# Expert pairs summed behind token masks, squares on VectorE, Sign on ScalarE, and new engine orders in a two-layer cross-attention and feed-forward kernel

## The chip, the cores and the metric

One Trainium2 chip, 8 cores. Each core computes one row of a batch of 8 with the same program, and the cores exchange nothing. The time is the device time of the slowest core in microseconds.

## The reference, cut to what matters

`x` is 8 x 512 x 256, the context 8 x 64 x 256. Everything is float32.

```python
x = x + xattn0(layernorm(x), ctx, wq, wk, wv, wo, rel_bias)      # 16 heads of 16, softmax with a position bias
x = x + moe(layernorm(x), router_w, router_b, expert_w, expert_b)  # 8 experts, one chosen per token
x = x + xattn1(layernorm(x), ctx, ctx, Wq, bq, Wk, bk, Wv, bv, Wo, bo)
x = x + ffn(layernorm(x), fast_b, w_fc, w_proj, u, v, gate)

# moe:  probs = softmax(xt @ router_w + router_b); gate = max(probs); idx = argmax(probs)
#       y = gate * (xt @ expert_w[idx] + expert_b[idx])
# ffn:  bitlinear(x, w): scale = clip(mean(abs(w), axis=1), 1e-5); tern = clip(round(w / scale), -1, 1)
#       h = bitlinear(x, w_fc) + gate * (x @ v.T @ fast_b.T @ u.T);  r = relu(h);  bitlinear(r * r, w_proj)
```

## The kernel before

A core's 512 tokens are four tiles of 128 rows; two tiles make a chunk `c` of 256 tokens (0 or 1). All of the work is cut into named pieces, `name/c`, and the table `PROGRAMS` lists by hand, for each engine, in which order it runs them. Engines run in order and meet at semaphores; PSUM banks are given to pieces by the table `HOMES`, and a piece waits (`free`) until the earlier tenant of its bank has been read.

The names used below, in the order of the data: `n0` to `n3` are the four layer norms (statistics on VectorE, `rsqrt` as a power on GpSimd, `normalised` on VectorE), `x0` to `x3` the transposes of the normalised rows on TensorE. In attention layer l (0 or 1), `q` is the query product, `m` four products per chunk whose row maxima VectorE takes, `t` transposes these, `s`, `sb` and `z` build the scores in PSUM (`sb` adds the position bias in layer 0, chunk 1), ScalarE's `z` pieces take the exponentials, `w` and `v` are the sums and the weighted sums, `d` and `r` turn the inverse sums around, and `oa`, `ob` are the output products of the two tiles. `g` is the router, `oh` its one-hot choice, `h` the transposed one-hots, `b` the chosen bias, and `ea0` to `eb3` are the expert products: a pair `ep` of experts (512 columns) by a tile (a or b). Each is six matmuls, since both sides are split in a high and a low float16 part (`xh`, `xl`, `ewh`, `ewl`). In the feed-forward, `c0` to `c3` are two hidden blocks each, `l` is the side path of rank 16, and `pa`, `pb` are the output products. `a`, `g0`, `f0`, `g1`, `f1` find powers of two that keep the float16 parts in range; `st` makes the row scales of the ternary weights.

The results of an expert pair leave PSUM on two ways. Pairs 0 and 1 (`gated`) are scaled by ScalarE into a buffer and added up by GpSimd (`add_shares`); pairs 2 and 3 are scaled and added by VectorE. In the feed-forward ScalarE takes relu and a float16 square (`rh`), GpSimd the float32 square `sq` (one of eight is on VectorE, line 1039), and VectorE the low part `rl = sq - rh` (line 1043), for which `pa`, `pb` wait. The rows of the ternary weights are summed on ScalarE (line 680), rounded on ScalarE (lines 689, 697) and clipped on VectorE (line 1012).

Of the kernel before, what the change touches and what calls it, by code (L numbers as in the profile page):

```python
# [17 lines left out]
P = 128  # L18
# [70 lines left out]
SQUARE_ON_DVE = {(3, 1)}  # L89
# [4 lines left out]
for _text in """  # L94
    bl 7 | sa 4 | ka0 2 | x0 1 6 | q0 2 0 | m00 3 5 | m01 4 6 | m02 2 2 | m03 1 7 | t0 6 5 | s0 2715 3624 | g0 2
    w0 3 5 | va0 1 | d0 3 4 | f0 0 | v0 1 6 | r0 7 2 | oa0 0 6 | ob0 7 5 | ka1 3 | x1 7 7 | eb0 1 4 | ea1 6 6
    g 0 4 | ea0 4 3 | eb1 1 7 | h 3 7 | eb2 5 4 | b 0 5 | ea2 2 7 | ea3 1 1 | eb3 3 6 | g1 7 | x2 2 2 | va1 5
    q1 4 1 | m10 7 3 | m11 6 4 | m12 3 7 | m13 6 6 | s1 4032 0713 | t1 6 2 | f1 0 | v1 2 6 | w1 6 3 | d1 5 3
    r1 5 2 | oa1 0 0 | ob1 1 5 | sr 0 | x3 7 5 | l 6 5 | c2 1 5 | c1 7 3 | c3 6 1 | c0 1 7 | pb0 4 1 | pa0 2 7
""".replace("\n", "|").split("|"):  # L100
# [23 lines left out]
    """,
    "dve": """
        n0a/0 bl/0 sa/0 n0b/0 n0c/0 n0a/1 ka0/0 k0/0 q0/0 n0b/1 m02/0 n0c/1 m01/0 m00/0 m03/0 a0/0 va0/0 q0/1 g0/0
        d0/0 m01/1 m02/1 m00/1 m03/1 f0/0 st/0 r0/0 we0/0 oa0/0 ob0/0 n1a/0 n1b/0 n1c/0 ka1/0 d0/1 x1/0 a1/0 we1/0
        g/0 r0/1 g1/0 we2/0 oh/0 ob0/1 oa0/1 n1a/1 gs/0 n1b/1 n1c/1 x1/1 we3/0 g/1 oh/1 gs/1 tf/0 b/0 e2/0 e3/0 n2a/0
        b/1 n2b/0 e2/1 n2c/0 e3/1 n2a/1 n2b/1 n2c/1 va1/0 m11/0 m12/0 m10/0 m13/0 f1/0 m13/1 tg/0 m10/1 m11/1 m12/1
        tw/0 tx/0 d1/0 r1/0 oa1/0 ob1/0 d1/1 n3a/0 n3b/0 n3c/0 r1/1 x3/0 oa1/1 ob1/1 l/0 n3a/1 n3b/1 n3c/1 c0/0 sr/0  # L130
        x3/1 c1/0 l/1 c2/0 c3/0 c0/1 c3/1 c1/1 ya/0 c2/1 yb/0 ya/1 yb/1
    """,
    "pe": """
        bl/0 sa/0 ka0/0 x0/0 q0/0 m00/0 m02/0 m01/0 m03/0 x0/1 t0/0 s0/0 z0/0 q0/1 g0/0 va0/0 w0/0 v0/0 d0/0 f0/0
        m01/1 m02/1 m03/1 m00/1 s0/1 r0/0 t0/1 sb/1 z0/1 oa0/0 ob0/0 ka1/0 w0/1 x1/0 d0/1 v0/1 g1/0 g/0 r0/1 ea0/0
        ob0/1 oa0/1 eb0/0 ea2/0 eb2/0 x1/1 h/0 eb1/0 ea1/0 g/1 ea0/1 b/0 h/1 eb0/1 ea1/1 ea3/0 eb1/1 eb3/0 ea2/1 b/1
        eb2/1 ea3/1 eb3/1 x2/0 va1/0 q1/0 m11/0 x2/1 m10/0 m12/0 m13/0 f1/0 q1/1 t1/0 s1/0 z1/0 m13/1 m10/1 m12/1
# [1326 lines left out]
```

## Time and profile before

| what | value |
|---|---|
| median of 3 runs (lowest, highest) | 128.68 us (128.63, 128.73) |
| the profiled execution's own time | 128.47 us |
| its span on the slowest core (core 0) | 126.7 us |
| TensorE busy | 104.3 us, 82% |
| VectorE busy | 75.5 us, 60% |
| ScalarE busy | 66.8 us, 53% |
| GpSimd busy | 43.4 us, 34% |
| spans of the eight cores | 124.3 to 126.7 us |

The span runs from the first to the last instruction of a core; 1.8 us of the execution lie around it. An engine that is busy for a small share can still be what the others wait for in one stage, so the stages are read one by one.

### The profile page before, as it was taken

The page shows a single profiled execution, that of the slowest core. Times are in us where ns is not written, and L with a number is a line of the kernel's source. Part 1 is how long each engine was busy: PE and PEld are TensorE (multiplying, and loading weights), DVE is VectorE, ACT ScalarE, POOL GpSimd, SP SyncE. Part 2 cuts the span into 40 slices and gives each one's busy share as a digit, 9 for nine tenths or more (in the row PEclk, how much of TensorE's full clock was granted, in tenths as well). Part 3 has the DMA queues.
Part 4 walks back from the last instruction along what each step waited for, and adds up shares of the span by engine and source line. Part 5 has one row for each costly group of instructions (what it writes and reads, how often), then busy time and mean ns, then how long its engine had stood idle before and what let it go on. Part 6 is the DMA issues. An engine that isn't in the chain of part 4 may idle for free. (4 is left out here: it accounts for less than half of the span.)

```text
span 126.7 us, 2171 instructions; the slowest of 8 cores (124.3 to 126.7 us)
## 1 busy us (share of the span) xinstructions
PE 104.3 (82%) x724; PEld 67.5 (53%) x726; DVE 75.5 (60%) x203; ACT 66.8 (53%) x147; POOL 43.4 (34%) x65
## 2 busy tenths in 40 slices
PE   0287876996799969999799998595988789989990
PEld 0275433663476836555344455471545368778880
DVE  0076065015793679947993997887713676665563
ACT  4101167649970969965572002649473313999700
POOL 8625300000000040036649801008950202576860
PEclk9999999999999999999999999999599999999999
DMA  3999999899300000000021000000591000000013
GB/s 49 208 302 308 318 303 341 189 211 315 122 3 0 0 5 0 0 0 0 0 57 31 0 0 3 3 5 0 105 194 33 0 0 5 0 0 5 0 39 126
DMA packets 9262, 10.38 MB, mean 82 GB/s; under 512 B 6460, under 2 KB 7428, under 8 KB 8740
## 3 DMA queue, kind: packets, MB, share of 16 engines
q1 hardware_dynamic: 9156, 10.22, 30.4%
q8 instruction: 6, 0.10, 0.3%
q10 hardware_dynamic: 96, 0.03, 0.1%
q14 instruction: 4, 0.03, 0.1%
HBM read 8.39 MB, written 0.55 MB: 71 GB/s over the span
## 5 line engine op out<-in xcount | busy, mean ns | idle before, releaser
L467 POOL TENSOR_TENSOR rstd<-ve,neghalf 128x2 f32<-128x2 f32 x8 | 5.6, 704 | 60.8 <-DVE ve L855 60.8
L1086 PE MATMUL ps<-ewh,xh 128*128 128x512 f16 x32 | 12.1, 379 | 0.0
L1086 PE MATMUL ps<-ewh,xl 128*128 128x512 f16 x32 | 12.1, 379 | 0.0
L1086 PE MATMUL ps<-ewl,xh 128*128 128x512 f16 x32 | 12.1, 379 | 0.0
L885 DVE TENSOR_REDUCE mx<-ps 128x8 bf16<-128x512 f32 x16 | 10.2, 686 | 3.0 <-PE ps L1086 2.7
L604 ACT ACTIVATE prob<-ps 128x512 f32<-128x512 f32 x16 | 8.4, 601 | 6.4 <-PE ps L1226 6.3
L537 POOL TENSOR_TENSOR ew_s<-prob 128x512 f32<-128x512 f32 x7 | 9.1, 1301 | 4.2 <-ACT prob L711 4.2
L566 ACT ACTIVATE xT<-ps 128x512 f32<-128x512 f32 x4 | 2.4, 598 | 15.1 <-PE ps L1143 15.1
L862 DVE TENSOR_SCALAR xn<-x,mv,rstd 128x256 f32<-128x256 f32 x16 | 6.0, 410 | 4.1 <-POOL rstd L467 4.0
L1086 PE MATMUL ps<-wvo_s,att 128*128 128x256 f32 x32 | 7.9, 389 | 0.5 <-DVE att L899 0.5
L959 DVE SCALAR_TENSOR_TENSOR x<-ps,gse,x 128x256 f32<-128x256 f32 x16 | 6.8, 479 | 2.3 <-PE ps L1086 2.0
L1143 PE MATMUL ps<-con_s,xn 128*128 128x128 f32 x32 | 6.2, 320 | 2.5 <-DVE xn L862 2.5
L1086 PE MATMUL ps<-xT,wq_s 128*128 128x256 f32 x16 | 7.5, 651 | 0.8 <-ACT xT L566 0.8
L1376 PE MATMUL ps<-xl,tfc 128*128 128x256 f16 x32 | 7.9, 273 | 0.0
L1375 PE MATMUL ps<-xh,tfc 128*128 128x256 f16 x32 | 7.9, 272 | 0.0
L1043 DVE TENSOR_TENSOR rl<-ew_s,rh 128x512 f16<-128x512 f32 x8 | 5.5, 691 | 3.9 <-POOL ew_s L537 3.7
L1086 PE MATMUL ps<-kbh,q 128*128 128x512 bf16 x14 | 5.2, 450 | 2.9 <-DVE q L875 1.5
L711 ACT ACTIVATE prob<-ps,cs 128x256 f32<-128x256 f32 x16 | 6.7, 468 | 1.7 <-PE ps L1379 1.7
L1395 PE MATMUL ps<-tpj,rl 128*128 128x256 bf16 x32 | 7.2, 273 | 0.0
L1394 PE MATMUL ps<-tpj,rh 128*128 128x256 bf16 x32 | 7.2, 272 | 0.0
L1086 PEld LDWEIGHTS ps<-wvo_s,att 128*128 128x128 f32 x32 | 5.7, 189 | 2.3 <-issue 1.7
L849 DVE BATCH_NORM_STATS2 st<-x 128x6 f32<-128x256 f32 x8 | 3.0, 418 | 6.5 <-DMA x<-x 6.2
(183 smaller groups left out, 252.2 us busy)
## 6 DMA issues: line engine op xcount, KB each, us to landing
ew_s<-ew SPq DMA_DIRECT2D x2, 1024.0 KB, 9.8
wp_s<-wp SPq DMA_DIRECT2D x1, 1024.0 KB, 14.8
wvo_s<-wvo SPq DMA_DIRECT2D x2, 512.0 KB, 12.3
wfc_s<-wfc SPq DMA_DIRECT2D x1, 1024.0 KB, 14.5
bst<-bias_lines SPq DMA_DIRECT2D x2, 320.0 KB, 6.3
x<-x SPq DMA_DIRECT2D x2, 256.0 KB, 4.6
wkq_s<-wkq SPq DMA_DIRECT2D x1, 512.0 KB, 8.3
out<-x SPq DMA_DIRECT2D x4, 128.0 KB, 1.7
```

The costliest lines, as they stand in the source:

```text
L537: pool.tensor_tensor(sq[:, ms, cols(c)], relu[:, ms, cols(c)], relu[:, ms, cols(c)], ALU.mult).then_inc(sq_ready[j][c], 1)
L604: act.activation(prob[l][:].rearrange("p (m r) t -> p m r t", m=KT)[:, :, r, cols(c)], psum(f"s{l}", c, r)[:].rearrange("p (m t) -> p m t" ...
L711: ins = act.activation(relu[:, m, cols(c)], psum(name, c)[:, h * W:(h + 1) * W], ACT.Relu, scale=cs[:, m:m + 1])
L862: dve.tensor_scalar(xn[n][:, i], xs[n][:, i], mv[n][:, i, 0:1], rstd[n][:, i:i + 1], ALU.subtract, ALU.mult).then_inc(xn_ready[n], 1)
L885: dve.tensor_reduce(dst, src, X, ALU.max).then_inc(emptied(f"m{l}{k}", c)[0], 1)
L959: return dve.scalar_tensor_tensor(xs[2][:, i], psum(expert_piece(ep, ii), c)[:, h * D:(h + 1) * D], gse[:, i, e:e + 1], xs[2][:, i], ALU.m ...
L1086: last = pe.matmul(dst, lhsT, rhs, start=n == 0, stop=n == len(terms) - 1)
L1143: last = pe.transpose(psum(name, c)[:, k * W + ii * P:k * W + (ii + 1) * P], xn[n][:, first_tile(c) + ii, k * P:(k + 1) * P], ident)
L1375: pe.matmul(dst, tfc[:, m, k], xh[3][:, k, cols(c)], start=k == 0, stop=False)
L1376: pe.matmul(dst, tfc[:, m, k], xl[3][:, k, cols(c)], start=False, stop=False)
L1394: pe.matmul(psum(name, c)[:, 0:D], rh[:, m, cs_], tpj[:, :, m], start=m == 0, stop=False)
L1395: last = pe.matmul(psum(name, c)[:, 0:D], rl[:, m, cs_], tpj[:, :, m], start=False, stop=m == FT - 1)
```

## The change

What it does:

- The input is loaded as four tiles, ahead of the constants and the context, and the loads on SyncE's queue stand in another order; the statistics of a tile start when the tile is there.
- Chunk 0's expert pairs 0 and 1 are computed as before. All other pairs are computed in twos: the products of pairs 2p and 2p+1 add up in one PSUM tile, from copies of the input in which a token whose expert isn't in the pair is zero. The masks come from a reduction (`turns`), two small matmuls (`mk`) that spread them over the partitions, and two ScalarE copies; VectorE multiplies (`xm`, `xn`).
- All expert results are added by VectorE; ScalarE's `gated` and GpSimd's `add_shares` are gone.
- All eight squares of the feed-forward are on VectorE.
- The row sums of `w_fc` are one reduction on VectorE in place of eight activations; the clip to -1, 0, 1 is ScalarE's Sign in place of VectorE's min and max.
- The hidden product is split: `c` holds the part that needs only `x3`, `i` the part that needs the side path, and the low parts of `xl` come after all high parts.
- `PROGRAMS` and `HOMES` are new for every engine.

```diff
-SQUARE_ON_DVE = {(3, 1)}
 PROGRAMS = {
     "sp": """
-        lc/0 lo/0 lx/0 ls/0 lk0/0 lx/1 lq0/0 le0/0 le1/0 lp/0 lv0/0 bs/0 lf/0 bm/0 bt/0 lb/0 lk1/0 lr/0 lv1/0 tf/0
+        xa/0 xb/0 lk0/0 xb/1 lc/0 xa/1 lo/0 lq0/0 ls/0 le0/0 bs/0 le1/0 bm/0 bt/0 lr/0 lv0/0 lf/0 lk1/0 lb/0 lv1/0
...
+def masked(ep, c):
+    return c > 0 or ep >= 2
+
+def expert_tile(ep, ii, c):
+    return expert_piece(2 * (ep // 2) if masked(ep, c) else ep, ii)
...
-            def gated(ep):
-                def piece(c):
-                    act.wait_ge(gse_ready, c + 1)
-                    for ii in range(I):
-                        i, name = first_tile(c) + ii, expert_piece(ep, ii)
-                        act.wait_ge(*filled(name, c))
-                        for h in range(2):
-                            e = 2 * ep + h
-                            ins = act.activation(share(e, c)[:, ii], psum(name, c)[:, h * D:(h + 1) * D], ACT.Copy, scale=gse[:, i, e:e + 1])
-                        ins.then_inc(emptied(name, c)[0], 1)
+            def masks(c):
+                act.wait_ge(*filled("mk", c))
+                act.activation(mask[c][:, 0], psum("mk", c)[:, 0:W], ACT.Copy)
+                act.activation(mask[c][:, 1], psum("mk", c)[:, 0:W], ACT.Identity, scale=-1.0,
+                               bias=ones[:, 0:1]).then_inc(emptied("mk", c)[0], 1)
...
+            def masked_x(part):
+                def piece(c):
+                    dst, own, done = ((xmh, xh, xmh_ready), (xml, xl, xml_ready))[part]
+                    dve.wait_ge(*emptied("x1", c))
+                    dve.wait_ge(*emptied("mk", c))
+                    dve.tensor_tensor(dst[:, :, :, cols(c)], bc(own[1][:, :, cols(c)], 1, 2), bc(mask[c], 2, KT),
+                                      ALU.mult).then_inc(done, 1)
...
+            def fc_sums(c):
+                dve.wait_ge(ld_fc, 16)
+                dve.tensor_reduce(sfc[:], wfc_s[:], X, ALU.add, apply_absolute_value=True).then_inc(fc_sums_done, 1)
...
+            def ternary(w, tern, half, rounded, done):
+                def piece(c):
+                    ms = half_of(tern, half)
+                    own = slice(ms[0], ms[-1] + 1)
+                    act.wait_ge(rounded, ms[-1] + 1)
+                    act.activation(tern[:, own], w[:, own], ACT.Sign, bias=minus_magic[:]).then_inc(done, 1)
...
-                    if (j, c) in SQUARE_ON_DVE:
-                        dve.wait_ge(*emptied(f"c{j}", c))
-                        dve.tensor_tensor(sq[:, ms, cols(c)], relu[:, ms, cols(c)], relu[:, ms, cols(c)],
-                                          ALU.mult).then_inc(sq_ready[j][c], 1)
+                    dve.wait_ge(*emptied(f"c{j}", c))
+                    dve.tensor_tensor(sq[:, ms, cols(c)], relu[:, ms, cols(c)], relu[:, ms, cols(c)],
+                                      ALU.mult).then_inc(sq_ready[j][c], 1)
```

The order of TensorE at the start. Of the kernel before, from the keys (`ctx_s,wk_s`) over the first chunk's transposes (`con_s,xn`) and query product (`xT,wq_s`) to the second chunk's query product:

```order
L1086 MATMUL ps<-ctx_s,wk_s 128x64 x4
L1143 MATMUL ps<-con_s,xn 128x128 x4
L1086 MATMUL ps<-xT,wq_s 128x256 x4
L1086 MATMUL ps<-kbh,q 128x512 x4
L1143 MATMUL ps<-con_s,xn 128x128 x4
L1188 MATMUL ps<-identb,mx 128x128 x2
L1206 MATMUL ps<-q,kbs 128x256 x8
L1226 MATMUL ps<-mT,selb 128x256 x8
L1086 MATMUL ps<-xT,wq_s 128x256 x4
```

Of the changed kernel, the same place (`vfb_s` is the side path's small product):

```order
L1079 MATMUL ps<-ctx_s,wk_s 128x64 x4
L1136 MATMUL ps<-con_s,xn 128x128 x8
L1079 MATMUL ps<-xT,wq_s 128x256 x4
L1358 MATMUL ps<-vfb_s 128x16 x2
L1079 MATMUL ps<-xT,wq_s 128x256 x4
L1079 MATMUL ps<-kbh,q 128x512 x4
L1199 MATMUL ps<-q,kbs 128x256 x8
L1181 MATMUL ps<-identb,mx 128x128 x2
```

Both chunks' transposes and query products now stand together, ahead of the products for the maxima.

The order of VectorE where the expert results of chunk 0 are added. Before (`x<-ps,gt,x` is the chosen bias, `x<-ps,gse,x` one expert's half of a PSUM tile):

```order
L1012 TENSOR_SCALAR tfn<-wfc_s 128x1024
L949 SCALAR_TENSOR_TENSOR x<-ps,gt,x 128x256 x2
L952 ISA
L959 SCALAR_TENSOR_TENSOR x<-ps,gse,x 128x256 x8
L978 ISA
L849 BN_STATS st<-x 128x6 x2
```

In the changed kernel, from the masked copies of chunk 0 (`rh<-xh,den` and `rh<-xl,den`: the copies lie in the buffer of `rh`, the masks in that of `den`) to the first expert results:

```order
L866 TENSOR_TENSOR xl<-ps,xh 128x2x256
L951 TENSOR_TENSOR rh<-xh,den 128x4x256
L951 TENSOR_TENSOR rh<-xl,den 128x4x256
L939 RECIPROCAL gt<-zs 128x2
L940 SCALAR_TENSOR_TENSOR gse<-oh,inv,gt 128x16
L943 TENSOR_TENSOR gsq<-gse 128x8
L918 SCALAR_TENSOR_TENSOR lg<-ps,ninv,con_s 128x16
```

The masked copies stand between the low part of `x1/1` and the gates, and behind these rows VectorE adds 20 halves of PSUM tiles where it added 16.

The order of VectorE in the feed-forward. Before, for the hidden blocks, with the only square that it had (`ew_s<-prob`):

```order
L1030 TENSOR_TENSOR t<-ps,t 32x256
L1043 TENSOR_TENSOR rl<-ew_s,rh 128x2x256 x3
L1039 TENSOR_TENSOR ew_s<-prob 128x2x256
L1043 TENSOR_TENSOR rl<-ew_s,rh 128x2x256 x2
L1052 TENSOR_TENSOR x<-ps,srow 128x256
```

In the changed kernel, the first blocks:

```order
L1034 TENSOR_TENSOR ew_s<-prob 128x2x256
L1038 TENSOR_TENSOR rl<-ew_s,rh 128x2x256
L866 TENSOR_TENSOR xl<-ps,xh 128x2x256
L1034 TENSOR_TENSOR ew_s<-prob 128x2x256
L1038 TENSOR_TENSOR rl<-ew_s,rh 128x2x256
```

Each low part has its square in front of it on the same engine now, and GpSimd has none.

## Rows read from the trace of the kernel before

**Rows 1.** The page: busy us and share of the span, by engine

```profile
PE 104.3 (82%) x724; PEld 67.5 (53%) x726; DVE 75.5 (60%) x203; ACT 66.8 (53%) x147; POOL 43.4 (34%) x65
```

**Rows 2.** Stretch, length, busy us of PE, PEld, DVE, ACT, POOL; granted clock, DMA

```profile
0.00:27.30 27.30, 17.77 (x71) 12.24 (x71) 8.66 (x31) 9.81 (x15) 8.25 (x21) 1.00 0.92 249
27.30:48.60 21.30, 18.27 (x170) 11.84 (x169) 13.94 (x41) 16.32 (x40) 1.76 (x2) 1.00 0.25 78
48.60:75.70 27.10, 26.42 (x136) 13.19 (x135) 21.52 (x57) 14.24 (x37) 12.56 (x11) 1.00 0.05 10
75.70:104.50 28.80, 23.15 (x192) 14.64 (x192) 18.63 (x50) 13.85 (x30) 9.25 (x21) 0.94 0.19 38
104.50:122.80 18.30, 17.80 (x159) 15.11 (x157) 11.03 (x23) 12.56 (x27) 11.48 (x10) 1.00 0.01 2
```

**Rows 3.** Timeline: start, length, engine, line, operation, idle time before and releaser

```profile
6.23 0.75 DVE L849 BATCH_NORM_STATS2 st<-x 128x6 f32<-128x256 f32 x2 [6.23 <-DMA x<-x]
...
11.50 3.75 PE L1086 MATMUL ps<-xT,wq_s 128*128 128x256 f32 x8 [0.78 <-ACT xT L566]
16.75 1.86 PE L1086 MATMUL ps<-kbh,q 128*128 128x512 bf16 x4 [1.50 <-DVE q L875]
21.13 2.09 PE L1206 MATMUL ps<-q,kbs 32*128 32x256 f32 x16
23.58 3.75 PE L1086 MATMUL ps<-xT,wq_s 128*128 128x256 f32 x8
34.01 1.15 PE L1206 MATMUL ps<-q,kbs 32*128 32x256 f32 x16 [0.71 <-issue]
...
82.15 1.99 PE L1086 MATMUL ps<-xT,wkq_s 128*128 128x256 f32 x8
```

**Rows 4.** Timeline: the scales, the bias product, the end of the scores, the first expert product

```profile
34.92 0.15 DVE L803 TENSOR_SCALAR amr<-ps 128x4 f32<-128x4 f32 x1
...
35.69 4.83 PE L1214 MATMUL ps<-bst,con_s 128*128 128x160 f32 x16
40.45 0.40 PE L1226 MATMUL ps<-mT,selb 32*128 32x256 bf16 x8
...
48.71 0.38 PE L1086 MATMUL ps<-ewh,xh 128*128 128x512 f16 x1
```

**Rows 5.** Groups: busy us, mean ns of one, idle before them: the expert results' ways

```profile
L959 DVE SCALAR_TENSOR_TENSOR x<-ps,gse,x 128x256 f32<-128x256 f32 x16 | 6.8, 479 | 2.3 <-PE ps L1086 2.0
L651 ACT ACTIVATE num<-ps,gse 128x256 f32<-128x256 f32 x4 | 1.9, 475 | 1.4 <-DVE gse L941 1.4
```

**Rows 6.** Groups: the operations that change engine, and those nearest to the new ones

```profile
L537 POOL TENSOR_TENSOR ew_s<-prob 128x512 f32<-128x512 f32 x7 | 9.1, 1301 | 4.2 <-ACT prob L711 4.2
L1043 DVE TENSOR_TENSOR rl<-ew_s,rh 128x512 f16<-128x512 f32 x8 | 5.5, 691 | 3.9 <-POOL ew_s L537 3.7
L632 ACT ACTIVATE ewh<-ew_s,sc 128x1024 f16<-128x1024 f32 x4 | 4.5, 1155 | 0.0
L680 ACT ACTIVATE tfn<-wfc_s 128x256 bf16<-128x256 f32 x8 | 3.3, 413 | 0.2
L1012 DVE TENSOR_SCALAR tfn<-wfc_s 128x1024 bf16<-128x1024 int16 x2 | 1.5, 760 | 0.0
L1039 DVE TENSOR_TENSOR ew_s<-prob 128x512 f32<-128x512 f32 x1 | 0.7, 683 | 0.0
L736 DVE TENSOR_REDUCE am<-u_s 128x1 f32<-128x128 f32 x1 | 0.3, 276 | 0.0
```

**Rows 7.** The chain that ended last: its last transposes, and its last VectorE part

```profile
108.05 0.63 PE ps L1143 x4
...
122.80 0.43 DVE x L1052
```

**Rows 8.** Span and mean granted TensorE clock of two of the cores

```profile
core 0: 126.7 us, clock 0.985
core 1: 124.3 us, clock 0.996
```

More of the change, by code:

```diff
@@ L128 @@
[L128 to L131, printed above, removed]
+        n0t/0 n0s/0 n0a/0 bl/0 n0t/1 n0b/0 n0s/1 n0a/1 n0c/0 n0b/1 n0c/1 ka0/0 sa/0 q0/0 k0/0 m03/0 m01/0 m00/0 m02/0
@@ L132 @@
+        l/1 c2/0 c0/1 c2/1 c1/1 c3/1 ya/0 yb/0 ya/1 yb/1
     """,
     "pe": """
[L134 to L137, printed above, removed]
@@ L162, in expert_piece, with x2_parts @@
     return f"e{'ab'[ii]}{ep}"
+def masked(ep, c):
+    return c > 0 or ep >= 2
+def expert_tile(ep, ii, c):
+    return expert_piece(2 * (ep // 2) if masked(ep, c) else ep, ii)
+def x2_parts(c):
+    return sum(len({expert_tile(ep, 0, done) for ep in range(E // 2)}) for done in range(c + 1))
 def first_tile(c):
@@ L310, in xattn_ffn @@
         rh, rl = (sb(n, [P, FT, T], F16) for n in ("rh", "rl"))
+        xmh, xml = (rh[:, part * 2 * KT:(part + 1) * 2 * KT].rearrange("p (q k) t -> p q k t", q=2) for part in range(2))
         ld32 = nc.dram_tensor("bias_lines32", (2, NL, NP), F32, kind="Internal").ap()
@@ new lines, in piece @@
+                    i, name = first_tile(c) + ii, expert_piece(ep, ii)
+                    dve.wait_ge(*filled(name, c))
+                    for h in range(2):
+                        gate = gsq[:, i, ep + h:ep + h + 1] if masked(ep, c) else gse[:, i, 2 * ep + h:2 * ep + h + 1]
+                        chain.upto(added[c, ii])
+                        ins = dve.scalar_tensor_tensor(xs[2][:, i], psum(name, c)[:, h * D:(h + 1) * D], gate, xs[2][:, i],
+                                                       ALU.mult, ALU.add)
+                        added[c, ii] = chain.did(ins)
@@ L979, in experts @@
+                    chain.upto(added[c, ii])
+                    dve.engine_nop().then_inc(emptied(name, c)[0], 1)
+                    dve.engine_nop().then_inc(x2_part[ii], 1)
                 return piece
@@ L1003, in row_scales @@
                 link(amax(G_FFN, C_SF, sfc[:]))
-            def ternary(w, tern, half, rounded, done):
-                def piece(c):
-                    ms = half_of(tern, half)
-                    dve.wait_ge(rounded, ms[-1] + 1)
-                    own = slice(ms[0], ms[-1] + 1)
-                    low16 = flat(w[:, own]).bitcast(I16).rearrange("p (n two) -> p n two", two=2)[:, :, 0]
-                    dve.tensor_scalar(flat(tern[:, own]), low16, 1.0, -1.0, ALU.min, ALU.max).then_inc(done, 1)
-                return piece
             def ffn_after():
@@ L1321, in chosen_bias, with masks @@
                 last.then_inc(filled("b", c)[0], 1)
+            def masks(c):
+                free("mk", c)
+                if c == 0:
+                    pe.wait_ge(identb_ready, 1)
+                pe.wait_ge(turns_ready, c + 1)
+                for ii in range(I):
+                    own = turns[:, first_tile(c) + ii, 0:1].broadcast_to([P, P])
+                    last = pe.matmul(psum("mk", c)[:, ii * P:(ii + 1) * P], own, identb[:], start=True, stop=True)
+                last.then_inc(filled("mk", c)[0], 1)
@@ L1335, in piece @@
-                    products(psum(name, c)[:], terms).then_inc(filled(name, c)[0], 1)
+                        own = xmh[:, q, k, cs_] if masked(ep, c) else xh[1][:, k, cs_]
+                        pe.matmul(psum(name, c)[:], own, ewh[:, k, EP[ep]], start=first and k == 0, stop=False)
+                        pe.matmul(psum(name, c)[:], own, ewl[:, k, EP[ep]], start=False, stop=False)
+                    if masked(ep, c):
+                        pe.wait_ge(xml_ready, c + 1)
+                    else:
+                        pe.wait_ge(*emptied("x1", c))
@@ L1336, in experts @@
+                    for k in range(KT):
+                        own = xml[:, q, k, cs_] if masked(ep, c) else xl[1][:, k, cs_]
+                        last = pe.matmul(psum(name, c)[:], own, ewh[:, k, EP[ep]], start=False, stop=last_one and k == KT - 1)
+                    if last_one:
+                        last.then_inc(filled(name, c)[0], 1)
                 return piece
```

215 lines of the change are left out of this document (101 added, 114 removed).

## The prediction, written before the changed kernel was run

> **What bounds the kernel now.** I read the page first: TensorE is busy for 104.3 of 126.7 us and no other engine for more than 60% [rows 1]. So time can come from two places only: TensorE's idle time, and matmuls that run slower than they could. The table by stage says where these are [rows 2]. Up to 27.3 us TensorE is idle for 9.5 us; the next stages leave 3.0, 0.7, 5.7 and 0.5 us. The expert stage (48.6 to 75.7) and the feed-forward (104.5 to 122.8) are full of matmuls; nothing that only frees ScalarE or GpSimd can shorten them.
>
> The timeline of the start shows the second source [rows 3]. Eight passes of the query product take 3.75 us at 11.5 and again at 23.58 us, and 1.99 us for the same shape at 82.15; the score product takes 2.09 us at 21.13 and 1.15 at 34.01. Until about 27.3 us TensorE so runs at the lower of its two levels (1.2 of 2.4 GHz), although the clock column says 1.00 there. Ahead of the change to the full level it had worked almost without a gap from 20.8 us on; the single query product at 11.5, with a gap of 1.5 us behind it, brought no change. And nothing starts before the first half of `x` has landed, at 6.23 us.
>
> **The change, part by part.** I follow TensorE's new order with durations from the rows and ask for each piece which input comes last.
>
> *Start.* The first tile of `x` is now the first load, half as large. The nearest row has 6.23 us for a load issued third; I take 3.5 to 4 us. It gains little by itself: GpSimd has to finish its memsets before the first power (5.3 us). The normalised rows are ready near 7.7 us (chunk 0) and 8.8 (chunk 1), where they were at 9.6 and 18.9. What matters is that both query products now stand side by side: transposes, 3.75 us, a small product, the second product, without a gap from about 9 us. I expect the full level from 13 to 15.5 us on, and the end of `q0/1` near 17 us; it was 27.3.
>
> The lead isn't ten us, since VectorE takes over: four maxima, a cast, two maxima, the scale of the first group, two more maxima. I get the exponentials of chunk 0 at 22.2 us (before 23.7), the scale chain of VectorE (at 34.92 us before [rows 4]) near 24.3, the last maximum at 26.2, the bias product (4.83 us [rows 4]) from 27.4 to 32.3, and the end of the scores at 32.7. Before it was 40.85. The lead is 8.1 us here.
>
> *Up to the experts.* The old order had done other things meanwhile, so part is given back. Behind the scores the chain goes over four exponentials (ScalarE, to 34.9), the weighted sums (35.5), the attention product on VectorE (36.2), `ob0`, `oa0` (38.2), the norm (41.2) and the transposes `x1/0` (42.1). The first expert matmul comes near 45.0 us, at 48.7 before [rows 4], and by then `oa0/1`, `ob0/1` (1.97 us) and `va1` (0.66) are done, which came later; the first is eight passes of 256 columns, as the 1.99 us in [rows 3]. The lead, in TensorE's work, is 3.7 + 1.97 + 0.66 = 6.3 us.
>
> *Expert stage.* The number of expert matmuls is the same: 96 at 0.215 us from start to start. `mk` adds four matmuls, some 0.4 us. What leaves: 16 activations of 475 ns (one of four groups of four in [rows 5]) and eight additions on GpSimd. None of that was on TensorE's way, the stage had 0.7 us of idle time in all; it is worth nothing directly. What comes onto VectorE: four additions of 479 ns [rows 5] and four masked copies of 1024 float16 elements. No row has such a copy. The bounds are 0.69 us, as for 512 float32 elements [rows 6], and 1.28 us (the nearest of 1024 elements, `ewl`'s float32 form); I take 0.7, because all operands have 16 bits, as in the clip of 1024 elements at 760 ns [rows 6]. The reduction of `w_fc` has 2048 elements: from 276 ns for 128 and 691 for 512 [rows 6], about 1.1 ns an element, 2.3 us; it falls between 28 and 31 us, where TensorE is in the bias product. The clips (four of 0.76) leave.
>
> The Trainium skill (VectorE: DVE Perf Modes, "The perf-mode tier table") has `tensor_tensor` of 16-bit operands in SBUF at twice the float32 rate, and only at the single rate for float32. By it a masked copy of 1024 elements takes as long as the 512 float32 elements do here, 0.69 us; no row here has the 16-bit form.
>
> A masked product waits for router, choice, `mk`, two ScalarE copies (0.37 + 0.47) and `xm`: some 3.3 us from router to copy. In chunk 0 the four unmasked pairs (5.2 us), `x1/1`, `b` and `g` cover it; in chunk 1 the four masked products of chunk 0 (5.2 us). ScalarE has four roundings and a Sign ahead of `mk/1` (4.7 us), which I find done at 55.9, just ahead of `mk/1` at 56.4. I charge 0.4 for `mk` and 0.5 for waits. `x2/0` comes at 69.9, 75.7 before.
>
> *Second attention.* The pieces are the same in another order. ScalarE's Signs (four, 1.15 us each by the activation of 1024 elements [rows 6]) stand where it had idle time. I find 4.5 us of idle in place of 5.7, and the chunk 1 transposes of the last norm (`x3/1`) at 101.5; they were at 108.05 [rows 7]. The lead is 6.5.
>
> *Feed-forward.* TensorE has 14.7 us of work behind `x3/1`, as before (122.7 - 108.05). But VectorE now has eight pairs of square and low part, 683 + 691 ns [rows 6] and some 0.1 us of semaphores, 1.5 us each; GpSimd's squares took 1301. Eight pairs, `xl` (0.69 by the rows of 512 elements) and the side path (0.42) from the first relu at 101.1: the last low part at 114.2, and four output products (1.8) behind it end at 116.0. TensorE's own sum gives 116.2. They tie; the squares are hidden by 0.2 us, and every further delay of VectorE is seen in the end.
>
> The sum: 6.5 us less work or waiting, and an end of TensorE at 116.2, not 122.7. I take off 0.8 us, for the hops between engines that I rounded to nothing in some forty steps. That is 5.7 off the profiled 128.47, or 122.8; the median of the runs shown lies 0.2 above that execution, too little to count.
>
> The Trainium skill (ScalarE: Activation LUTs, "Rules for kernel authors") speaks against one part: min and max belong on VectorE, per element much faster for 16-bit data. The rows agree, 760 against 1155 ns for 1024 elements [rows 6]. It doesn't decide here, since ScalarE gets lighter by more than it takes on.
>
> **The rivals.**
>
> *The end is VectorE's* (0.15). For it: the tie above. If each pair takes 1.85 us instead of 1.5, because relu, `rh`, square and low part run one behind the other, eight pairs end 2.8 us later: 125.6. Against it: ScalarE needs 1.43 us a pair (two of 468 and one of 631 ns, pipelined) and works ahead.
>
> *The start isn't gained* (0.09). If TensorE stays at its lower level up to 27 us, `q0/1` costs 1.8 us more, both score products 0.9 each and the maxima's products 0.4: 4.0 us, 126.8. For it: 3.75 us of matmuls at 11.5 didn't raise it. Against: that stretch had a gap behind it, and the new one is twice as long.
>
> *More is gained* (0.15). Core 0's granted clock falls to half at 88 to 92 us (mean 0.94 in that stage [rows 2]), core 1's hardly (0.996, span 124.3 [rows 8]). The stretch holds a sum product and a score product; the latter's two levels are 0.94 us apart [rows 3], so I take 1.5 us for both, an estimate. If the denser order keeps the clock up on the slowest core, and the 0.8 us of slack isn't needed: 120.5 to 121.3.
>
> *The masks stall TensorE: slower* (0.06). The mechanism is `mk/1` on ScalarE behind roundings that wait for VectorE's row scales. If these come late the masked products of chunk 1 stand still. It decides from 6 us of idle; at 6.5 us, and with the clock falling in the pause (1.5), the lead of 6.5 is gone and the time is 128.5 + 1.5 = 130.0. For it: the four products of chunk 0 cover only 5.2 us of it. Against: even a delay of 3 us costs half of the lead.
>
> **How the numbers follow.** The forecast, a lead that is kept within about 1.5 us, has 0.55: 122.8, on its own 121.3 to 124.5. The range takes in the gain above with some slack, and goes up to the lost start: 119.8 to 127.0. It leaves out the slower case and the tails of the others, 0.15 in all. A change of 0.2% is about what a measurement of this kernel can tell: faster 0.90, the same 0.04 (a lost start together with a VectorE end), slower 0.06.
>
> **What would show it.** Right: the second query product ends before 18 us, at the full rate; the score bias product starts near 27.4; the first expert matmul near 45 with TensorE's idle time in the stage below 1.5 us; `x3/1` near 101.5; GpSimd busy for some 23 us; VectorE above 80. Wrong: idle time of TensorE ahead of masked products with ScalarE or VectorE as releaser, a wait of the output products for `rl`, slow score products in the first 20 us.

## The result, and the profile after

The changed kernel takes 121.98 us (median, 121.62 to 122.80); the kernel before took 128.66 us on the same chip. The ratio is 0.949, with a 95% interval of 0.944 to 0.954. The forecast was 122.8, so the median is 0.8 us better. The profiled execution is the slowest of the four and took 122.8 us; that it meets the forecast to the tenth is chance, and two parts of the sum behind it are off and cancel.

The page of the changed kernel, as in [rows 1]:

```profile
span 121.0 us, 2177 instructions; the slowest of 8 cores (117.5 to 121.0 us)
PE 100.9 (83%) x730; PEld 64.8 (54%) x730; DVE 83.2 (69%) x219; ACT 62.4 (52%) x123; POOL 22.8 (19%) x51
```

GpSimd fell from 43.4 to 22.8 us and VectorE rose from 75.5 to 83.2, as announced. But the slowest core is a thing of its own now. Span and granted clock of each core:

```profile
core 0: 117.5 us, clock 1.000
core 1: 121.0 us, clock 0.986
core 2: 118.2 us, clock 1.000
core 3: 117.6 us, clock 1.000
core 4: 120.2 us, clock 0.995
core 5: 117.9 us, clock 1.000
core 6: 118.0 us, clock 1.000
core 7: 120.5 us, clock 0.986
```

Five cores are done by 118.2 us; 1, 4 and 7 need 2 to 3 us more. In the other three executions the clock of 0.986 stands on cores 2, 3 and 5, on core 5 and on core 3, so it isn't a property of a core. Two cores have to be read. Core 3 first, its start and its milestones on TensorE (start, length, operation, idle time before and its releaser), to be held against [rows 3, 4]:

```profile
10.61 3.00 PE L1079 MATMUL ps<-xT,wq_s 128*128 128x256 f32 x8
14.09 1.99 PE L1079 MATMUL ps<-xT,wq_s 128*128 128x256 f32 x8
...
20.38 0.38 PE L1079 MATMUL ps<-kbh,q 128*128 128x512 bf16 x1
20.59 0.38 PE L1079 MATMUL ps<-bmax,identb 128*128 128x512 bf16 x1
...
27.40 4.79 PE L1207 MATMUL ps<-bst,con_s 128*128 128x160 f32 x16
...
44.40 0.38 PE L1341 MATMUL ps<-ewh,xh 128*128 128x512 f16 x1
...
99.49 0.60 PE L1136 MATMUL ps<-con_s,xn 128*128 128x128 f32 x4
```

The second query product runs at the full level and ends at 16.1 us; it ended at 27.3 before. The bias product starts at 27.40 (forecast 27.4) and the first expert product at 44.40 (forecast 45.0). The last row is `x3/1`, forecast at 101.5. Now core 1, the slowest:

```profile
9.83 0.69 PE L1136 MATMUL ps<-con_s,xn 128*128 128x128 f32 x2 [1.14 <-DMA con_s<-con]
...
12.58 3.32 PE L1079 MATMUL ps<-xT,wq_s 128*128 128x256 f32 x8
...
16.37 1.99 PE L1079 MATMUL ps<-xT,wq_s 128*128 128x256 f32 x8
...
19.96 1.15 PE L1199 MATMUL ps<-q,kbs 32*128 32x256 f32 x16 [0.73 <-DVE mx L882]
...
22.23 0.57 PE L1079 MATMUL ps<-kbh,q 128*128 128x512 bf16 x1 [0.31 <-issue]
22.59 0.63 PE L1079 MATMUL ps<-bmax,identb 128*128 128x512 bf16 x1
...
30.82 4.79 PE L1207 MATMUL ps<-bst,con_s 128*128 128x160 f32 x16
...
47.83 0.38 PE L1341 MATMUL ps<-ewh,xh 128*128 128x512 f16 x1
```

It is 2.0 us late at the first query product. The chain of waits begins with the reason, a tile of `x` that took 6.30 us to land, where its group's median is 4.0; the constants are late too (the idle 1.14 above). Then 1.1 us more go, for the products of 0.38 us take 0.6 here:

```profile
3.07 6.30 DMA x<-x
```

VectorE waits for it with the statistics of chunk 1 (at 7.43 on core 3):

```profile
9.39 0.43 DVE L841 BATCH_NORM_STATS2 st<-x 128x6 f32<-128x256 f32 x1 [2.03 <-DMA x<-x]
```

The columns of the next table are stretch, length, TensorE's busy time, its granted clock, the DMA share and GB/s (core 1):

```profile
20.00:22.00 2.00, 1.38 (x18) 1.00 0.92 222
22.00:24.00 2.00, 1.77 (x5) 0.57 0.95 299
24.00:26.00 2.00, 2.00 (x14) 0.58 1.11 350
26.00:28.00 2.00, 1.91 (x32) 1.00 0.87 272
```

The clock fell to about half behind three pauses (0.73, 0.54 and 0.31 us) and came back 4 us later. Core 7 shows the same; core 3 has the same pauses 2 us earlier and no fall.

Behind the first expert product all eight cores are alike: from it to the end of the span it is 73.0 to 73.2 us. Before, that distance was 76.7 to 76.9 us on five cores and 77.9 to 78.0 on the three whose clock fell at 88 to 92 us. I call it **the back** from here on, and what lies ahead of it **the front**; they separate the causes better than the total, which adds the two on whichever core is last. Between the two kernels the split doesn't cut the same work: the old order has `ob0/1`, `oa0/1` and `va1` (1.97 + 0.66 us of TensorE) behind the first expert product, the new one ahead of it. So some 2.6 of the 3.7 us by which the back is shorter are work that moved to the front.

### The profile page after: what moved, and what is told of

Its sections match the earlier page's. It is cut to its first block, busy times and chain, and to the rows that moved or that the text cites. A ratio compares the mean times of both kernels' runs of the same rounds, so it can differ in the third digit from the quotient of the medians.

```text
span 121.0 us, 2177 instructions; the slowest of 8 cores (117.5 to 121.0 us)
## 1 busy us (share of the span) xinstructions
PE 100.9 (83%) x730; PEld 64.8 (54%) x730; DVE 83.2 (69%) x219; ACT 62.4 (52%) x123; POOL 22.8 (19%) x51
## 4 chain that ended last, share of the span: by engine, by line
PE 53%; DVE 25%; ACT 7%; DMA 5%; issue 4%; SPq 2%; POOL 1%; DVEq 0%; POOLq 0%
PE ps L1079 16%; PE ps L1341 6%; PE ps L1349 6%; PE ps L1342 6%; DMA x<-x 5%; DVE rl L1038 5%; DVE ew_s L1034 4%; DVE mx L882 4%; PE ps L1207 4%; PE ps L1136 3%; DVE st L910 2%; DVE x L907 2%; PE ps L1199 2%; ACT rdx L651 2%; PE ps L1313 2%
## 5 line engine op out<-in xcount | busy, mean ns | idle before, releaser
L564 ACT ACTIVATE xT<-ps 128x512 f32<-128x512 f32 x4 | 2.4, 598 | 13.3 <-PE ps L1136 13.3
L1341 PE MATMUL ps<-ewh,rh 128*128 128x512 f16 x24 | 9.1, 379 | 0.0
L1342 PE MATMUL ps<-ewl,rh 128*128 128x512 f16 x24 | 9.1, 379 | 0.0
L1349 PE MATMUL ps<-ewh,rh 128*128 128x512 f16 x24 | 7.2, 379 | 0.0
L1136 PEld LDWEIGHTS ps<-con_s,xn 128*128 128x128 f32 x32 | 3.8, 156 | 5.6 <-issue 2.8
L975 DVE SCALAR_TENSOR_TENSOR x<-ps,gsq,x 128x256 f32<-128x256 f32 x12 | 5.8, 484 | 0.9 <-PE ps L1349 0.4
L651 ACT ACTIVATE rdx<-rd 128x256 f32<-128x256 f32 x8 | 2.9, 410 | 6.8 <-DVE rd L889 6.8
L1034 DVE TENSOR_TENSOR ew_s<-prob 128x512 f32<-128x512 f32 x8 | 5.5, 689 | 0.3 <-ACT prob L702 0.3
L1199 PE MATMUL ps<-q,kbs 32*128 32x256 f32 x64 | 4.6, 398 | 1.4 <-DVE mx L882 1.3
## 6 DMA issues: line engine op xcount, KB each, us to landing
wp_s<-wp SPq DMA_DIRECT2D x1, 1024.0 KB, 16.1
```

The source lines that it names most:

```text
L1034: dve.tensor_tensor(sq[:, ms, cols(c)], relu[:, ms, cols(c)], relu[:, ms, cols(c)], ALU.mult).then_inc(sq_ready[j][c], 1)
L1136: last = pe.transpose(psum(name, c)[:, k * W + ii * P:k * W + (ii + 1) * P], xn[n][:, first_tile(c) + ii, k * P:(k + 1) * P], ident)
L1199: pe.matmul(psum(f"s{l}", c, r)[:, m * W:(m + 1) * W], kbs[l][rows, m].rearrange("p h s -> p (h s)"), q32[l][rows, m, cols(c)], start=m == ...
L1341: pe.matmul(psum(name, c)[:], own, ewh[:, k, EP[ep]], start=first and k == 0, stop=False)
L1342: pe.matmul(psum(name, c)[:], own, ewl[:, k, EP[ep]], start=False, stop=False)
L1349: last = pe.matmul(psum(name, c)[:], own, ewh[:, k, EP[ep]], start=False, stop=last_one and k == KT - 1)
```

## The experiments

Ratios are to the kernel before, run beside them. Spans, fronts and backs are from the profiled execution.

**The start alone, taken back.** On the changed kernel, the transposes and the query product of chunk 1 go back behind chunk 0's maxima and scores, with their copies on ScalarE. VectorE's order stays as changed.

```
 pe:  bl/0 ka0/0 x0/0
-     x0/1 q0/0 sa/0 q0/1 m01/0 m03/0 m00/0 m02/0 s0/0 t0/0 m00/1 m01/1 g0/0 z0/0
+     q0/0 sa/0 m01/0 m03/0 m00/0 m02/0 x0/1 s0/0 t0/0 z0/0 q0/1 m00/1 m01/1 g0/0
```

> The changed kernel with one thing undone: the second chunk's transposes and query product stand behind the first chunk's maxima and scores again (TensorE and ScalarE), all else as changed. If most of the gain comes from the start, because TensorE is at its full level from the middle of the first query product on and the scores of chunk 1 come early, this gives back 3 to 4.5 us: 125 to 126.5, with TensorE at its lower level up to some 25 us. Rival, the gain of the start lies in the earlier input load and the other queue order: it stays within 1 us of the changed kernel's 122.0.

Measured 130.5 us, ratio 1.016 (1.013 to 1.020): all of the lead is gone and more. The back is unchanged (73.0 to 73.4); the front is 51.8 to 55.8 us where it was 44.4 to 47.8. Core 3 shows why it is twice my estimate:

```profile
17.98 1.87 PE L1079 MATMUL ps<-kbh,q 128*128 128x512 bf16 x4 [1.69 <-DVE q L872]
...
24.18 3.59 PE L1079 MATMUL ps<-xT,wq_s 128*128 128x256 f32 x8
29.34 0.38 PE L1079 MATMUL ps<-kbh,q 128*128 128x512 bf16 x1 [1.57 <-issue]
```

I had counted the slow matmuls (3.5 to 4 us). The chain is longer: chunk 1's maxima can only start behind its query product, the score scale waits for them, and the bias product for that; it came at 36.29 instead of 27.40, and the first expert product at 53.31 instead of 44.40: the 8.9 us pass on whole. The slow matmuls are the smaller part of it. The bias product is within 0.5 us of the kernel before (35.77 on core 3); that this run is slower than the kernel before fits the new order behind it, which has 2.6 us more work ahead of the experts.

**The start alone, added to the kernel before.** `x` first, both chunks' transposes and query products side by side, the rest as before.

```
 sp:  -lc/0 lo/0 lx/0 ls/0 lk0/0 lx/1    +lx/0 lc/0 lo/0 lx/1 ls/0 lk0/0
 pe:  -x0/0 q0/0 m00/0 m02/0 m01/0 m03/0 x0/1 t0/0 s0/0 z0/0 q0/1
      +x0/0 x0/1 q0/0 q0/1 m00/0 m02/0 m01/0 m03/0 t0/0 s0/0 z0/0
```

> The kernel before with the start alone changed: x is loaded first (in halves of 256 tokens), and transposes and query products of both chunks stand side by side on TensorE, ScalarE and VectorE; nothing else. If the start is the cause of the gain, this is 3 to 5 us faster than 128.66: 123.7 to 125.7. Rival, the gain needs the whole new order, as the old order of the scores, sums and output products behind it gives the lead back: 127 to 128.7.

Measured 130.8 us, ratio 1.018 (1.015 to 1.022): slower than before by 2 us, which neither side had expected. VectorE's copy of the second query product kept its old place. The second query product is early, but what it feeds (the maxima of chunk 1) still stands behind chunk 0's weighted sums in the old order. TensorE waits 1.99 us for the late second normalised chunk and 2.31 for maxima, and the bias product comes at 36.44 (35.77 before) on core 3. An early input is worth nothing until its consumers move too.

**The whole front, added to the kernel before.** Every engine's order up to the first expert as in the changed kernel, with its PSUM tiles; the old back; `x` loaded first in its two halves, SyncE's other loads as before.

```
 pe:  bl/0 ka0/0 x0/0 x0/1 q0/0 sa/0 q0/1 m01/0 m03/0 m00/0 m02/0 s0/0 t0/0 m00/1 m01/1 g0/0 z0/0 ...
 sp:  ... lq0/0 le0/0 le1/0 lp/0 lv0/0 bs/0 lf/0 bm/0 bt/0 ...        (as before)
```

> Kernel before with the changed kernel's whole order up to the first expert, on every engine (both query products side by side, maxima and bias-key products of chunk 1 ahead of the sums, ten PSUM homes), and its old expert stage, second attention and feed-forward; x loads first as halves. The run with only the loads and query products moved was 2 us slower than before. Theory (the lead lies in the whole order of the first attention): bias product at 27.5 to 29.5 us, first expert product at 44.5 to 47 where it was 48.7, time 124.5 to 126.5. Rival (the old expert stage, tuned to its late start, stalls behind choice, roundings and sums, and gives the lead back): first expert at 45 to 47 but 127 to 130 in all. Another (the order alone doesn't gain the lead, the split statistics and smaller loads are needed): first expert not before 48.

Measured 135.7 us, ratio 1.055 (1.049 to 1.062), slower than any theory said. The front is 52.2 to 54.3 us, though both query products were done at 18 us on core 3, and one row gives the largest part:

```profile
26.66 0.59 PE L1083 MATMUL ps<-kbh,q 128*128 128x512 bf16 x1 [5.01 <-DMA bmax<-bias_lines]
```

`bmax` is the table of position biases, which the maxima of chunk 1 need. SyncE issues its load when the three stores of `bias_lines` (7 KB each) have landed. In this run, and in the kernel before, that is at 22.5 us; in the changed kernel at 13.35. SyncE's queue in the three, core 3: this run, before, changed:

```profile
22.50 0.81 SPq L395 DMA_DIRECT2D bmax<-bias_lines x2
```

```profile
22.52 0.81 SPq L398 DMA_DIRECT2D bmax<-bias_lines x2
```

```profile
13.35 0.81 SPq L417 DMA_DIRECT2D bmax<-bias_lines x2
```

Before, the stores stood behind 2 MB of expert weights and 1.5 MB of `wp` and `wvo` and took 13.3 us to land; in the changed kernel they stand behind 1 MB of expert weights (`le0`) and take 6.0. In both, another 1.3 MB had been issued ahead of these. The Trainium skill (DMA: Bandwidth & Descriptors, "Queues, rings and completion order") says that each DMA engine takes its descriptors in ring order; these rows agree, for 7 KB need about as long as what is queued ahead of them. In the old order it cost nothing: the table landed near 26 us and its first use was at 31.7. So the earlier `bs bm bt` on SyncE, which the prediction left out altogether, is a condition of its front: the wait is shown, though no run moved these stores alone. Behind the wait the products take 0.63 us and the granted clock is 0.89 (27 to 45 us).

The table isn't all. The back is longer too, 78.4 to 80.5 us against 76.7 to 78.0, and that with `ob0/1` and `oa0/1` already done. The old expert stage waits behind the new front, here for ScalarE to empty a tile:

```profile
60.47 0.39 PE L1083 MATMUL ps<-ewh,xh 128*128 128x512 f16 x1 [1.88 <-ACT att L648]
```

Another 1.6 us go in waits for the next norm (0.2 before). So this run has both rivals in it: a front that was held up, and a stage that gives time back. No run separates the two.

**No masks, VectorE adds everything.** On the changed kernel each pair of experts has a PSUM tile of its own; the masks and the masked copies are gone, and VectorE adds 32 halves of tiles, not 20.

```
 def masked(ep, c):
-    return c > 0 or ep >= 2
+    return False
```

> The changed kernel without masks: each pair of experts has its own PSUM tile, VectorE adds 32 halves of tiles where it adds 20, the four masked copies and the mask products are gone; the rest of the order stands. VectorE's work in the stage grows by 12 additions less four copies, some 12 x 0.45 - 4 x 0.65 = 2.8 us. If VectorE was close to the bound of the stage, the second attention starts later by up to that: 123.5 to 125. Rival, masks are worth nothing and cost 0.4 us of TensorE: 121.6 to 122.2.

Measured 129.1 us, ratio 1.004 (1.001 to 1.007). That is beyond either expectation. The front is as changed, the back is 78.7 to 80.5 us in place of 73.1. TensorE waits for a tile that VectorE has not emptied, and again at the next norm (core 3):

```profile
58.38 0.39 PE L1341 MATMUL ps<-ewh,xh 128*128 128x512 f16 x1 [2.02 <-DVEq L979]
```

**No masks, the work shared as before.** To be fair to the old way, ScalarE reads experts 0 to 3 and GpSimd adds them (16 activations, eight additions); VectorE adds the other 16 halves.

> Changed kernel without masks, every pair of experts in a tile of its own, as in the run without masks before; but the eight tiles of experts 0 to 3 are read by ScalarE (16 activations of about 475 ns, scaled by the gate) and added on GpSimd (eight additions of 512 float32 elements), as the kernel before had it, and VectorE adds the 16 halves of experts 4 to 7. Theory of the prediction (the evictions that the masks took away stood beside TensorE and were worth nothing directly): first expert product near 45 us on an undisturbed core, TensorE idle under 1 us in the stage, time 121.5 to 123.5. Rival (VectorE, ScalarE and GpSimd together don't empty the PSUM tiles as fast as TensorE fills them once nothing else waits in the stage, and chunk 0 of the next norm waits for the last additions): 124.5 to 127; TensorE waits for tiles and at the first transposes of the next norm.

Measured 132.7 us, ratio 1.036 (1.030 to 1.043). That is beyond its rival too. VectorE stood still for 7.04 us behind GpSimd's last addition before it could start its own of chunk 1, and the PSUM tiles stayed full meanwhile. That is the fault of this order, so it was run again with the expert pieces and their PSUM tiles in the order of the kernel before.

```
-     g/0 eb0/0 ea0/0 h/0 eb1/0 x1/1 ea1/0 b/0 g/1 eb2/0 ea2/0 eb3/0 ea3/0 h/1 eb0/1 ...
+     g/0 ea0/0 eb0/0 ea2/0 eb2/0 x1/1 h/0 eb1/0 ea1/0 g/1 ea0/1 b/0 h/1 eb0/1 ...
```

> As the run with the old share of the evictions (no masks; ScalarE and GpSimd take experts 0 to 3, VectorE 4 to 7), but the order of the expert pieces and their PSUM tiles are those of the kernel before: pairs 0 and 2 of chunk 0 first, chunk 1 mixed in, the chosen bias late. In the run before this one VectorE stood still for 7.0 us behind GpSimd's additions, which may be the order's fault and not that of the missing masks. Theory of the prediction (evictions beside TensorE are worth nothing directly if the order suits them): TensorE idle under 1.5 us in the stage, time 122.5 to 124.5. Rival (the masks are worth several us in this order, since with 16 more evictions and eight additions some engine is behind at the stage's end): 125 to 129, with TensorE idle at the first transposes of the next norm.

Measured 128.9 us, ratio 1.004 (0.999 to 1.008). The front is as changed (44.27 on core 3), the back is 77.3 to 77.4 us on the three cores that kept their clock and 79.0 to 79.2 on the others. TensorE's two long waits on core 3:

```profile
52.21 0.39 PE L1374 MATMUL ps<-ewh,xh 128*128 128x512 f16 x1 [1.94 <-ACT att L674]
72.56 0.66 PE L1169 MATMUL ps<-con_s,xn 128*128 128x128 f32 x4 [3.10 <-DVEq L1012]
```

In the best of the three orders tried without masks, then, they are worth the 4.2 us between 73.1 and 77.3. That is an upper bound. The kernel before has no masks either, and its back of 76.8 us holds some 2.6 us more of TensorE's work; a better order without them may exist, and that stays open.

**Squares back on GpSimd.** Seven of the eight, as the kernel before had them.

```
+SQUARE_ON_DVE = {(3, 1)}
 pool: ... n3a/1 +c0/0 c1/0 c3/0 c2/0 c0/1 c2/1 c1/1 ya/0 yb/0
```

> The changed kernel with seven of the eight squares back on GpSimd. After the last norm VectorE is busy without a gap up to its last low part at 112.2 us on core 3, and TensorE ends at 114.2. If both tie, as the prediction has it, taking 4.8 us from VectorE gives nothing: within 0.4 us of 122.0. Rival, the end is VectorE's: 1 to 2 us faster. A third way: GpSimd's square of 1.3 us makes each low part later by 0.6 us and the last output products wait for it: up to 0.6 us slower.

Measured 123.4 us, ratio 0.959 (0.954 to 0.964), which touches the changed kernel's interval at its edge. The back decides: 74.1 us on all eight cores, 1.0 more. `rl` waits for GpSimd seven times, 6.4 us in all, and TensorE for `rl` 1.3 us in all. So the squares on VectorE are worth 1.0 us; expected were 0.4 at most from the tie and 0.6 from GpSimd's slower square.

**Clips back on VectorE.** The Signs of ScalarE are min and max again, in a hole of VectorE ahead of chunk 1's maxima.

```
 dve: ... n2c/1 f1/0 +tf/0 tg/0 tw/0 tx/0 m13/1 ...
 act: ... -tw/0 ... -tf/0 ... -tg/0 ... -tx/0 ...
```

> Changed kernel with the four ternary clips back on VectorE (min and max on the low 16 bits, 0.76 us each), at a place where VectorE had 2.7 us of idle time before the second attention's maxima of chunk 1, and the Signs off ScalarE; everything else as changed. Theory of the prediction (the change of engine is worth nothing at this place, since the cover is 2.7 us of idle time of VectorE): within 0.4 us of the changed kernel, 121.6 to 122.4. Rival (VectorE is the engine that TensorE waits for in the second attention; 3.0 us of clips against 2.7 us of cover, with the maxima of chunk 1 behind them): 0.3 to 1.5 us slower, 122.4 to 123.5. Another (ScalarE's Signs delayed the roundings and masks): up to 0.5 us faster.

Measured 122.8 us, ratio 0.962 (0.954 to 0.969), not separable from the changed kernel. The back is 72.7 to 72.8 us, 0.4 less on every core, though the time is in the range of the slower rival; it is the front that varies (45.3 to 48.0 us). The last low part of core 3 as changed, and of core 0 with the clips:

```profile
110.46 0.69 DVE L1034 TENSOR_TENSOR ew_s<-prob 128x512 f32<-128x512 f32 x1
111.54 0.69 DVE L1038 TENSOR_TENSOR rl<-ew_s,rh 128x512 f16<-128x512 f32 x1 [0.39 <-DVE ew_s L1034]
```

```profile
111.30 0.69 DVE L1034 TENSOR_TENSOR ew_s<-prob 128x512 f32<-128x512 f32 x1
112.03 0.69 DVE L1038 TENSOR_TENSOR rl<-ew_s,rh 128x512 f16<-128x512 f32 x1
```

With the Signs the last pair has a hole of 0.39 us, with the clips none, and the end moves by as much. So the last low part sets the end of the changed kernel: VectorE had won the tie, by less than half a us. The Trainium skill (ScalarE: Activation LUTs, "Rules for kernel authors") puts min and max on VectorE; the back agrees, by 0.4 us. What makes the hole stays open.

**Filling products.** The `FILL` table of the kernel puts products of zeros ahead of a piece, into its own PSUM tile.

```
-FILL = {}
+FILL = {("s0", 0): 3, ("t0", 0): 2, ("m00", 1): 1, ("s0", 1): 2, ("t0", 1): 4}
```

> Changed kernel with twelve matmuls of 128x512 zeros (bfloat16) into PSUM tiles that are about to be written anyway: three ahead of chunk 0's scores, two ahead of its maxima's transposes, one ahead of chunk 1's next bias-key product, two and four ahead of chunk 1's scores and transposes. They stand in the pauses of 0.73, 0.54, 0.31 and 1.11 us in which cores 1 and 7 lost their granted clock (0.57 at 22 to 26 us). Theory (the slowest cores of the changed kernel lose 1 to 1.5 us to the clock behind these pauses): the products of 0.63 us on a late core come down to 0.38, the spans of the slowest cores fall by about 1 us, the others stay at 117.5 to 118.2; time 120.8 to 121.5 us where the changed kernel has 122.0. Rival (the clock fell because the core began late, or the filling products delay what follows): no change of the slowest or 0.3 to 1 us more on every core; 122 to 123.

Measured 121.5 us, ratio 0.948 (0.942 to 0.954). By the ratio this is no change. The mechanism worked: the clock of 0.986 stands on 7 of 32 cores in four executions of the changed kernel and on none of 40 here, and no core has a slow product between 20 us and the experts, though core 0 is later than core 1 of the changed kernel was. Its row of 12.89 in place of 12.58, and what follows:

```profile
12.89 3.62 PE L1079 MATMUL ps<-xT,wq_s 128*128 128x256 f32 x8
...
22.91 0.38 PE L1079 MATMUL ps<-bmax,identb 128*128 128x512 bf16 x1
```

From the second query product to the bias product it is 13.04 us on core 0; it was 14.45 on core 1 and 13.31 on core 3 of the changed kernel. So the 1.1 us of the clock are had back and 0.3 us more, and the slowest span is 120.1, not 121.0. Core 7 is the exception, with 14.29 us. It waits for the bias table, which has little slack in the changed order as well:

```profile
21.65 0.38 PE L1079 MATMUL ps<-kbh,q 128*128 128x512 bf16 x1 [1.21 <-DMA bmax<-bias_lines]
```

Then the same with twelve more at the very start:

```
+FILL also {("bl", 0): 7, ("ka0", 0): 2, ("x0", 0): 3}
```

> Changed kernel with the twelve filling matmuls of the run before, and twelve more at the very start, while TensorE waits for loads: seven ahead of the bias lines, two ahead of the key product, three ahead of chunk 0's transposes. Theory (what keeps the first query product at 2.2 to 3.7 us, not 1.99, is that TensorE idles until 7 us, and work of any kind raises the granted level sooner): the first query product takes 1.99 us on all cores, bias product 1 to 1.6 us earlier, time 120.0 to 121.0. Rival (the start waits for x and con_s, not for TensorE, and the zeros delay the key product behind them): no core earlier at its bias product by more than 0.5 us, time 121 to 122.5.

Measured 121.6 us, ratio 0.944 (0.939 to 0.949), the lowest of all, but its interval touches that of the changed kernel. The time is in the rival's range, not in the theory's. The first query product takes 1.97 us on three cores, as the theory had it, and 2.6 to 3.4 on the others. The early fills have a price: on six cores the granted clock falls to between 0.50 and 0.65 at 8 to 12 us, where it is 1.00 on all eight cores of the changed kernel. Slowest span 119.5.

**Other orders of the loads.** `x` ahead of everything:

```
-xa/0 xb/0 lk0/0 xb/1 lc/0 xa/1 lo/0 lq0/0 ls/0
+xa/0 xb/0 xb/1 xa/1 lo/0 lk0/0 lc/0 lq0/0 ls/0
```

> Changed kernel with the four loads of x ahead of the key weights and the context, the position constants fifth, and on TensorE the transposes of chunk 0 ahead of the key product. Theory (the slowest cores are those on which one tile of x lands late, 6.3 us behind its issue at 3.07 on core 1, since other loads share the DMA engines): normalised rows earlier by up to 1.5 us on the slow cores, first query product near 11 us on all, slowest core 118.5 to 119.5 us of span, time 120 to 121. Rival (the key weights and the context, now later, hold the key product and the maxima): the first query product earlier, but key product and masked keys 1 us later, VectorE's maxima 0.5 to 1 us later; time 122 to 123.

Measured 123.0 us, ratio 0.959 (0.952 to 0.965), the rival's range. The last tile of `x` is there by 8.1 us on every core, and then the transposes wait 2.1 to 3.2 us for the constants on seven of them. The other try has the twenty-four filling products, the constants third, the context later, and the three small stores ahead of `le0`:

```
+xa/0 xb/0 lo/0 xb/1 lk0/0 xa/1 lc/0 lq0/0 ls/0 bs/0 le0/0 le1/0 bm/0 bt/0
```

> Changed kernel with the twenty-four filling matmuls of the run before, and SyncE's loads anew: position constants (with the identity that the transposes need) third, the last x tiles fourth and sixth, the context seventh, and the three stores of the bias lines ahead of the first 1 MB of expert weights, where they stood behind it. Theory (the spread of the cores, 117.5 to 120 us, comes from loads that share the DMA engines: the late x tile, the constants and the query weights; the expert weights, issued at 5.4 us, compete with them): first query product at 10.5 to 11.5 us on all cores, slowest span 118.5 us or less, time 119.8 to 120.8. Rival (the total of bytes ahead of the query product is what counts, so its start stays at 11.4 to 13.4 us, and the expert weights are now late for ScalarE's sums, which the copies of the second query product stand behind): 121.5 to 123.

Measured 123.6 us, ratio 0.959 (0.953 to 0.965): the rival, and 0.6 us beyond its range. The spread of the cores did shrink (120.1 to 121.2), but to the late side. The key product waits for the context, and all behind it (core 3):

```profile
10.06 1.97 PE L1079 MATMUL ps<-ctx_s,wk_s 128*128 128x64 f32 x8 [4.68 <-DMA ctx_s<-ctxT]
```

TensorE's order takes the four inputs in turn, and moving one up only makes another last. Neither shows a gain over the order of the changed kernel.

## Why the prediction was right, and where not

The sum compared the slowest core of before (core 0) with a core that meets no disturbance after. Cut at the first expert product and at `x3/1`, with the slowest core of after (core 1) and core 3 of both:

| part | forecast gain | core 0 to core 1 | core 3 to core 3 |
|---|---|---|---|
| front, to the first expert product | 3.7 | 0.9 (48.71 to 47.83) | 4.4 (48.79 to 44.40) |
| from there to `x3/1` | 2.8 (2.6 of it moved work) | 4.2 (59.3 to 55.1) | 3.1 (58.2 to 55.1) |
| `x3/1` to the end of the span | 0 | 0.6 (18.7 to 18.1) | 0.6 (18.7 to 18.1) |
| allowance for hops | -0.8 | 0 | 0 |
| sum | 5.7 | 5.7 | 8.1 |

- **The mechanism of the start: right.** Query products side by side, the full level from the second on, `q0/1` done by 16.1 us on core 3 (forecast 17, bound 18; 18.4 on core 1), bias product 27.40 against 27.4, first expert product 44.4 to 45.1 on five cores against 45.0.
- **Its size on the core that counts: wrong, 0.9 us in place of 3.7.** The step that failed is the transposes and query products "without a gap from about 9 us", with normalised rows ready at 7.7 and 8.8. Core 1 normalises chunk 1 only from 11.2 us, core 3 from 9.2, and the first tile was read at 4.7 to 4.8 on both, not 3.5 to 4. I worked out one core, and `x`, constants and context must land on all eight. The latest core gives the time. On cores 1, 4 and 7 that cost 2.7 to 3.4 us, of which some 1.1 are the clock on 1 and 7. The fills took the clock's part back; the loads' part stays.
- **What the start rests on: incomplete.** The prediction followed the query products through the new order, and never asked for the bias table. Taken out of the new order, the early query products cost 8.5 us; put into the old one alone they lose 2. With the old loads the new front waits 5 us for the table, and the old expert stage behind it loses time as well. The changed kernel has all of it. That the milestones came out right is partly luck: `bmax` was there in time, on core 3 by some 2.5 us.
- **"More is gained" came true beside it.** The old core 0 lost 1.1 us to the clock in the second attention (78.0 against 76.9 for the back), no core of after did. It had been priced at 1.5 us, as a rival, with 0.15.
- **The masks: mis-stated.** "Worth nothing directly" holds against the old stage, which had only 0.7 us of idle time. It doesn't hold in the changed kernel: without masks its back was longer by 4.2 us or more, in either way of sharing. Without them the stage waits for tiles and for the next norm, and so does the old stage behind the new front. The stage itself went as forecast (core 3 busy for 26.99 of 27 us from 45 to 72).
- **The masked copy: right.** All four take 0.69 us for 1024 elements (taken: 0.7, bounds 0.69 to 1.28). The Trainium skill (VectorE: DVE Perf Modes, "The perf-mode tier table") gives `tensor_tensor` with 16-bit operands in SBUF twice the float32 rate, and the trace agrees: 687 ns, as 512 float32 elements (one masked copy of core 3).

```profile
56.07 0.69 DVE L951 TENSOR_TENSOR rh<-xh,den 128x1024 f16<-128x1024 f16 x1
```

- **The feed-forward: its order right, its sizes small errors.** Most pairs take 1.3 to 1.4 us from start to start, not 1.5. `x3/1` to TensorE's last product is 14.7 us, the figure that I used, but before it had been 15.6 (core 0), so 0.9 was gained where I had 0; behind TensorE's end 0.3 of it went again. The tie exists, and VectorE won it by about 0.4.
- **The allowance of 0.8 was not needed.** On the pair of cores 0 and 1, what cancelled the missing 2.8 us of the front was 1.4 more in the middle (1.1 of it the clock of the old core 0), 0.6 at the end and this 0.8.

So the forecast of 122.8 is a sum of a front that is 2.8 us too good for the slowest core and a back that is 2.8 too bad. Its range would have held either error alone. These are sizes from one execution of each kernel; which core is slowest changes between executions.

## What to carry to other kernels

Split the time at a milestone behind which all cores are alike, and read ahead of it every core: the latest of eight gives the time, a typical one only the mechanism. When a piece moves forward, list for each of its consumers all inputs, the loads and the small stores in a queue behind large loads too; cover of 5 us disappears with the move. And ask of a part that looks worthless what it carries in the new order, not what it cost in the old.

## What the runs showed of the hardware

- Three stores of 7 KB need 6.0 us behind 1 MB of weight loads and 13.3 behind 3.5 MB, with 1.3 MB of smaller loads issued ahead of these in both (medians, core 3).
- The same pauses of 0.73, 0.54 and 0.31 us cost two of eight cores half of the clock for 4 us and left the others alone; with products of zeros in them all eight stayed at the full level there. With twelve more at the very start the clock fell on six cores to between 0.50 and 0.65 at 8 to 12 us.
- Of the four loads of 128 KB each of `x` on core 1, with a median of 4.0 us, one took 6.3 us, and the first query product waited for it.
